# Moving the first scores of a decoder tile one slot ahead, with a new order of the work in a slot

**Profiler page.** How to read it: one execution, slowest core, us unless ns; L and a number is a source line. 1 busy time by engine, 2 the same in 40 slices (tenths; PEclk the granted TensorE clock), 3 DMA queues, 4 the chain that set the end, 5 groups by cost and what they waited for, 6 DMA issues and landing times. The chain is left out here.

```text
span 219.6 us, 6800 instructions
## 1 busy us (share of the span) xinstructions
PE 190.1 (87%) x2169; PEld 139.6 (64%) x2169; DVE 175.3 (80%) x599; ACT 116.2 (53%) x331; POOL 102.3 (47%) x173
## 2 busy tenths in 40 slices
PE   4968799999999999999999988688369899999920
PEld 1354475577577568568568556464139899999920
DVE  3237878898898898898999987759847999999950
ACT  2234545565565565565565555320036988888810
POOL 1034323743753653563463677725605244555560
PEclk9999999999999999999999999958957999999995
DMA  6632544654545685730321010100112133300100
GB/s 206 225 94 73 150 136 150 165 146 128 159 121 151 168 233 140 187 100 24 99 70 30 1 38 27 43 22 26 38 36 76 46 96 91 83 27 23 34 15 0
DMA packets 22594, 20.18 MB, mean 92 GB/s; under 512 B 4103, under 2 KB 17420, under 8 KB 22560
## 3 DMA queue, kind: packets, MB, share of 16 engines
q1 hardware_dynamic: 21024, 17.24, 27.7%
q0 software_dynamic: 1248, 2.12, 3.0%
q10 hardware_dynamic: 288, 0.39, 0.6%
HBM read 16.10 MB, written 4.10 MB: 92 GB/s over the span
## 5 line engine op out<-in xcount | busy, mean ns | idle before, releaser
L1422 POOL DMA_INDIRECT out<-res,xs x23 | 22.3, 970 | 23.0 <-issue 18.1
L1332 POOL TENSOR_SCALAR ve<-mv 128x1 f32<-128x1 f32 x32 | 6.1, 190 | 53.3 <-DVE mv L975 38.0
L956 DVE TENSOR_REDUCE sc_max<-ps_sc 128x16 f32<-128x1024 f32 x16 | 19.6, 1223 | 13.1 <-PE ps_sc L433 13.1
L810 ACT ACTIVATE kbd<-qkt,cst 128x128 f32<-128x128 f32 x64 | 20.4, 389 | 15.3 <-POOL qkt L1404 15.3
L727 PE MATMUL ps_sc<-w_sb,ht_sb 128*128 x184 | 24.4, 276 | 0.2 <-issue 0.2
L1415 POOL DMA_INDIRECT pages<-x,place_i x16 | 16.2, 1011 | 16.9 <-DVE place_i L1184 13.3
L433 PE MATMUL ps_sc<-kbd,qkt 32*64 32x256 f32 x256 | 21.1, 400 | 2.9 <-ACT kbd L810 2.6
L781 ACT ACTIVATE pbt<-ps_bt 128x512 f32<-128x512 f32 x32 | 17.5, 595 | 11.4 <-PE ps_bt L470 11.3
L727 PEld LDWEIGHTS ps_sc<-w_sb,ht_sb 128*128 128x128 f32 x184 | 22.4, 192 | 0.4 <-issue 0.4
L513 PE MATMUL ps_s<-kt_sb,xt 128*128 128x512 f32 x32 | 19.4, 689 | 1.4 <-DMA xt<-in_x_t 1.4
L963 DVE TENSOR_TENSOR sd_sb<-ps_sc,sc_max 128x1024 f32<-128x1024 f32 x16 | 19.3, 1209 | 0.1
(11 more groups left out here) (178 smaller groups left out, 457.7 us busy)
## 6 DMA issues: line engine op xcount, KB each, us to landing
x_and_scale<-in_x_and_scale SPq DMA_DIRECT2D x15, 320.0 KB, 3.7
near_sb<-in_w SPq DMA_DIRECT2D x8, 256.0 KB, 2.6
w_sb<-in_w SPq DMA_DIRECT2D x8, 256.0 KB, 4.4
pages<-blank SPq DMA_DIRECT2D x23, 65.0 KB, 3.2
xs<-pages SPq DMA_DIRECT2D x23, 65.0 KB, 1.8
xt<-in_x_t SPq DMA_DIRECT2D x16, 64.0 KB, 3.2
ct<-in_ctx_t SPq DMA_DIRECT2D x16, 64.0 KB, 2.0
mk<-in_mask SPq DMA_DIRECT2D x16, 64.0 KB, 2.1
```

Of the source, the lines that this page charges most:

```text
L810: mm = nc.scalar.activation(kbd[p.place][:, :, h, :], qkt[p.place][:, P:2 * P].rearrange("p (n k) -> p n k", n=2), ACT.Copy, scale=cst[:, ...
L956: nc.vector.tensor_reduce(sc_max[:, :], ps_sc[:, :].rearrange("p (h k) -> p h k", k=S), AX.X, ALU.max).then_inc(scmax_ready, 1)
L1422: pool.indirect_dma_start(out, bass.IndirectOffsetOnAxis(xs[done.index][:, D:D + 1].bitcast(U32), 0), res[done.place][:, :], None, bounds_ ...
```

**Timings so far.**

- time, median of 3 runs: 223.64 us (222.66 to 224.81)
- profiled execution: its time, and its span: 221.41 us, 219.6 us
- busy share of the span: PE, DVE, ACT, POOL: 87%, 80%, 53%, 47%
- PE busy, 40 to 100 us: 10.0 of each 10 us
- PE busy, 0 to 30 us and 140 to 170 us: 22.3 and 20.6 of 30 us
- DVE busy, 40 to 100 us: 8.0 to 8.9 of each 10 us
- largest scores (DVE L956), subtraction (DVE L963), mean: 1.22 us, 1.21 us
- PE product of the first values (L594): from its start to the next group's, in a full slot: 0.98 us
- root of a variance on POOL (L1332 and L1334), mean: 0.19 + 0.56 us
- page scatter on POOL (L1415), mean: 1.01 us
- granted TensorE clock, 10 to 140 us: full

**Computes.**

```python
# x, ctx (32, 64, 128); 16 heads of 8; 8 experts, hidden width 512
def attn(q, k, v):                       # k, v: 512 x 128, shared by all tokens
    scale = q[:, ::16].reshape(32, 512)  # one row of factors per sequence
    p = softmax(einsum('bsd,td->bst', q, k) * scale[:, None, :])
    return p @ v
x = layernorm(x + attn(x, k, v))
qh, kh = rope(heads(x @ Wq)), rope(heads(ctx @ Wk)); vh = heads(ctx @ Wv)
a = softmax(where(mask == 0, -1e4, qh @ kh.T / sqrt(8)))
x = layernorm(x + (a @ vh) @ Wo + bo)
p = softmax(x @ router_W + router_b)     # top-1 of 8 experts
x = layernorm(x + p[top] * (relu(x @ W1[top] + b1[top]) @ W2[top] + b2[top]))
```

**Change tried.** The score product, the scaling and the exponential of tile `a + 1` run in the slot of tile `a`. TensorE transposes the exponentials of `a` first in the slot, and its product with the values now stands ahead of `project_out(w)`. VectorE's order is new in every full slot: `subtract_largest(q)` is last, behind `first_sum(a)` and the rope of `p`. GpSimd takes the root of `a` in its own slot and the rope sum ahead of the root of `w`. The input tiles `xt` and `x_and_scale` are in three buffers and loaded two slots ahead. At the end of the pipeline the five scatters of the second batch run without a root between them, the last batch's ranks are counted before the expert stage, and the idle products are more by one in two slots.

```diff
@@ sync: loads, three buffers (AHEAD = 3) @@
-                    after = Tile(a.group + (a.place + 1) // 2, 1 - a.place)
-                    if not isinstance(after.index, int) or after.index < NT:
-                        load_first(after)
+                    if a.index == 0:
+                        load_first(Tile(0, 1))
+                    if a.index + 2 < NT:
+                        load_first(Tile(a.group + 1, a.place))
@@ tensor: full_slot, also for the last tile @@
-                if a.index != 1:
+                if a.index == 0:
                     keys_scores(a)
-                if a.index == 0:
                     keep_warm(1, ps_bt[:, 0:BANK])
                     keys_scores(Tile(0, 1))
-                if a.index == 1:
-                    keep_warm(1, ps_bt[:, 0:BANK])
+                transpose_p(a)
                 if q:
                     set_mask(q)
                 if p:
                     project_keys(p)
+                    if a.done < NT:
+                        keys_scores(Tile(a.done // 2, a.done % 2))
                 if q:
                     near_scores(q)
                 if c:
                     transpose_x2(c)
                 if q:
                     far_scores(q)
-                if a.index == 1:
-                    transpose_p(a)
                 if p:
                     transpose_x1(p)
                 if q:
                     values(q, c)
+                first_values(a)
                 if w:
                     project_out(w)
-                if a.index != 1:
-                    transpose_p(a)
...
-                first_values(a)
-                if r:
                     attend(r)
@@ tensor: the last two slots @@
-                    keep_warm(2, ps_bt[:, 0:BANK])
+                    keep_warm(3, ps_bt[:, 0:BANK])
...
-                    keep_warm(1, ps_bt[:, 0:BANK])
+                    keep_warm(2, ps_bt[:, 0:BANK])
+                    rank(NB - 1)
@@ tensor: expert_slot @@
-                if x and x.index == 0:
-                    rank(NB - 1)
@@ scalar: full_slot @@
-                first_exponentials(a)
-                if a.index == 1:
-                    copy_p(a)
+                if a.index == 0:
+                    first_exponentials(a)
+                copy_p(a)
+                if a.done < NT:
+                    first_exponentials(Tile(a.done // 2, a.done % 2))
...
-                if a.index != 1:
-                    copy_p(a)
                 if r:
                     exponentials(r)
+                if p:
+                    keys_by_head(p)
...
@@ vector: the reciprocal of the sums is apart from first_sum @@
+            def invert_sums(a):
+                dve.wait_ge(p_ready, a.done)
+                wait_before(dve, r1_ready, a)
+                nc.vector.reciprocal(p_inv[:, :], p_sum[:, :]).then_inc(pinv_ready, 1)
...
@@ vector: full_slot @@
+                if a.index == 0:
+                    scale_scores(a)
+                    negate_max(a)
+                if p:
+                    normalise1(p)
+                invert_sums(a)
                 if w:
                     sums_inverted(w)
-                if a.index != 1:
-                    scale_scores(a)
+                if a.done < NT:
+                    scale_scores(Tile(a.done // 2, a.done % 2))
                 if w:
                     attended(w)
-                if a.index != 1:
-                    negate_max(a)
...
-                if p:
-                    normalise1(p)
+                if a.done < NT:
+                    negate_max(Tile(a.done // 2, a.done % 2))
...
                 if q:
                     largest_scores(q)
                 if w:
                     second_sum(w)
-                if q:
-                    subtract_largest(q)
+                first_sum(a)
+                if p:
+                    rope_products(p)
                 if w:
                     second_moments(w)
                 if p:
-                    rope_products(p)
+                    swap_pairs(p)
                 if c:
                     add_router_bias(c)
-                if p:
-                    swap_pairs(p)
-                first_sum(a)
+                if q:
+                    subtract_largest(q)
@@ vector: the slot with w as its first tile @@
-                    normalise2(Tile((w.index - 1) // 2, (w.index - 1) % 2))
                     full_pages()
+                    normalise2(Tile((w.index - 1) // 2, (w.index - 1) % 2))
+                    other_pages()
+                    normalise2(w)
                     add_router_bias(c)
-                    normalise2(w)
-                    other_pages()
@@ gpsimd: slot @@
                     if p:
-                        root1(p)
                         mask_as_number(p)
                         add_out_bias(p)
                     if a.done == NT:
                         scatter(0)
...
+                    root1(a)
                     if p:
                         rope_sum(p)
                     if w:
+                        root2(w)
                         normalise2(w)
...
                 elif r:
-                    for t in range(BATCHES[1][0], BATCHES[1][0] + 3):
+                    for t in range(*BATCHES[1]):
                         scatter(t)
                     root2(w)
                 elif w:
                     root2(w)
-                    for t in range(BATCHES[1][0] + 3, BATCHES[1][1]):
-                        scatter(t)
```

More of the change, by code:

```diff
@@ L38 @@
 RING = 4
+AHEAD = 3
 ROW = D + 2
@@ L120, in decoder_kernel @@
         r_b = bias_bc[:, D:]
-        xt = [sb(f"xt{n}", [P, P]) for n in range(2)]
-        xs_in_sb = [sb(f"x_and_scale{n}", [P, D + T]) for n in range(2)]
+        xt = [sb(f"xt{n}", [P, P]) for n in range(AHEAD)]
+        xs_in_sb = [sb(f"x_and_scale{n}", [P, D + T]) for n in range(AHEAD)]
         xk = [both[:, 0:D] for both in xs_in_sb]
@@ L291, in decoder_kernel @@
         out_stored = [sem(f"out_stored{n}") for n in range(RING)]
-        xt_in = [sem(f"xt_in{n}") for n in range(2)]
-        x_in = [sem(f"x_in{n}") for n in range(2)]
+        xt_in = [sem(f"xt_in{n}") for n in range(AHEAD)]
+        x_in = [sem(f"x_in{n}") for n in range(AHEAD)]
         ident_in = sem("ident_in")
@@ L368, in load_first @@
             def load_first(a):
[L369 to L373, removed]
+                wait_before(sp, s_ready, a, AHEAD)
+                wait_before(sp, s_scaled, a, AHEAD)
+                wait_before(sp, r1_ready, a, AHEAD)
+                home = a.index % AHEAD
+                load(xt[home][:, :], x_t[:, bass.ts(a.index, P)], xt_in[home])
+                load(xs_in_sb[home][:, :], x_and_scale[bass.ts(a.index, P), :], x_in[home])
             def load_expert(e):
@@ L510, in keys_scores @@
             def keys_scores(a):
-                pe.wait_ge(xt_in[a.place], a.landed)
+                pe.wait_ge(xt_in[a.index % AHEAD], (a.index // AHEAD + 1) * 16)
                 wait_before(pe, s_scaled, a)
-                nc.tensor.matmul(ps_s[:, :], xt[a.place][:, :], kt_sb[:, :], start=True,
+                nc.tensor.matmul(ps_s[:, :], xt[a.index % AHEAD][:, :], kt_sb[:, :], start=True,
                                  stop=True).then_inc(s_ready, 1)
@@ L633, in full_slot @@
                     transpose_scores(r)
-                first_values(a)
-                if r:
                     attend(r)
             def slot(a, p, q, r, w, c):
-                if a and a.done < NT:
+                if a:
                     full_slot(a, p, q, r, w, c)
[L641 to L656, removed]
                 elif p:
@@ L833, in full_slot @@
                     copy_rank(0)
-                if p:
-                    keys_by_head(p)
-                if c and c.index == BATCHES[0][1]:
                     exp_logits(0)
             def slot(a, p, q, r, w, c):
-                if a and a.done < NT:
+                if a:
                     full_slot(a, p, q, r, w, c)
[L842 to L850, removed]
                 elif p:
@@ L929, in scale_scores @@
                 dve.wait_ge(s_ready, a.done)
-                dve.wait_ge(x_in[a.place], a.landed)
+                dve.wait_ge(x_in[a.index % AHEAD], (a.index // AHEAD + 1) * 16)
                 wait_before(dve, p_ready, a)
-                nc.vector.tensor_tensor_reduce(out=s_sb[:, :], in0=ps_s[:, :], in1=scale_bc[a.place],
+                nc.vector.tensor_tensor_reduce(out=s_sb[:, :], in0=ps_s[:, :], in1=scale_bc[a.index % AHEAD],
                                                scale=1.0, scalar=-3.0e38, op0=ALU.mult, op1=ALU.max,
@@ L1001, in normalise2 @@
                                         ALU.mult).then_inc(x2_ready, 1)
+            def invert_sums(a):
+                dve.wait_ge(p_ready, a.done)
+                wait_before(dve, r1_ready, a)
+                nc.vector.reciprocal(p_inv[:, :], p_sum[:, :]).then_inc(pinv_ready, 1)
             def first_sum(a):
```

(34 more changed lines are left out.)

**Forecast.** TensorE paced full slots at 7.94 us; the change would close a score-buffer loop of about 9.1 us. Full slots 12 us, slots 2 and 3 0.5 each, routing 2, less 1.5 and 1: about 12 more, 235.5 us (228 to 240, 8 in 10).

**After the run.** Change in run time: +6.2%.

| | before | after |
|---|---|---|
| time, median of 10 runs each | 222.52 us (220.60 to 225.48) | 236.60 us (234.35 to 239.23) |
| ratio after to before | | 1.0622, 95% interval 1.0562 to 1.0682 |
| profiled execution: time, span | 221.41 us, 219.6 us | 238.38 us, 236.6 us |

The kernel became 6% slower. The profiled execution of after is one of its longer ones: TensorE's mean granted clock was 0.939 of full speed in it, against 0.959 in the shortest of the ten (234.35 us).

The account below looks back on a forecast made before the run.

Parts of the forecast that it names:

- the full slots: Steady slots of the pipeline: 1.1 us more in each of some 11, 12 us together.
- The loop: Mask product, scores, maxima, subtraction, next mask product over the one score buffer: closes at about 9.1 us, against 7.94 us a slot.
- four terms: Maxima to subtraction's end 5.15 us, output projection's delay 0.6, mask to maxima 2.34, next tile's score product 1.06.
- the wait for the output projection: Output projection behind the 0.98 us product with the values: delays the sum VectorE needs by an estimated 0.6 us.
- TensorE's own work: TensorE's work in a full slot, 7.94 us before: the change removes none of it.
- The sum: All costs less all gains over the whole kernel: about 12 us more in all.
- the routing arithmetic: In front of the maxima in the last three slots: lengthens the chain between mask products, 2 us more.
- slots 2 and 3: Early pipeline slots with less work in them: lose about 0.5 us each.
- the two ends: Gains at the kernel's start and at the expert stage: perhaps 1 us and 1.5 us off.
- The first slots: Start of the pipeline, where the exponential comes earlier: perhaps 1 us gained.
- The five scatters without roots between them: Start of the expert stage: two roots of 0.75 us each no longer in between, 1.5 us gained.

**Why the prediction was right, and where its terms missed.**

**Right: the direction, the place and the mechanism.** The forecast was 235.5 us, 236.6 us were measured (222.5 us before). The main cause is the new order inside the full slots: it made a slot 8.93 us long instead of 7.94 us, and the stretch from the third to the last mask product 9.9 us longer (102.92 to 112.85 us). It closes a loop over the one buffer of the second attention's scores: mask product, scores, maxima, subtraction, next mask product. VectorE's subtraction now comes after the first sum, the rope products and the shuffle, the next tile's score product stands between mask and scores, and the output projection, which VectorE waits 0.70 us for, stands behind the product with the values. The loop was put at 9.1 us and took 8.93 us: 3.20 us from the mask to the maxima (3.40 forecast), 5.59 us from there to the end of the subtraction (5.75 forecast), 0.14 us to the next mask. (The forecast's four terms add up to 9.15 us, 1.2 us above 7.94; it went on with 1.1 us.) Before, there were 2.7 us of slack in this loop. Within the loop it is the wait for the output projection that decides, not the maxima, which have 0.70 us to spare; the forecast had estimated this delay at 0.6 us. The Trainium skill, "PSUM — Partial Sum Buffer", section "Specifications (TRN2)", gives 8 banks per partition, each of 512 float32 values; the kernel's six declared tensors fill them (two are of two banks), which agrees with there being one score buffer.

**Shown on the chip.** With only the mask product moved behind the key projection and the next tile's score product, which takes these two out of the loop, the changed kernel took 231.8 us and a slot 8.62 us; from the third to the last mask product it took 4.0 us less. With only the subtraction put last in the kernel before, the slot went from 7.94 to 8.20 us and the kernel to 226.6 us (ratio 1.020).

**Missed: that the loop is the only limit.** The prediction had TensorE's own work unchanged at 7.94 us a slot. In truth the new order also lengthened TensorE's row to about 8.5 us, hidden behind the loop (8.62 us with the mask product later, of which 0.16 us are the near scores' wait for it). Before, the 0.98 us product with the values stood between the transposed scores and the product of the second attention, while ScalarE took the exponentials; now TensorE waits for them (1.41 us from one group to the other). With the mask product later, the values back in that place, and the first sum and its root taken later on VectorE and GpSimd, the slot fell on to 8.33 us. The remaining 0.39 us is read from the trace, not isolated: mostly the wait for the second sum, which the transposes of the exponentials had covered, and the near scores' wait for the mask in front of them. The sum was not hurt by this miss, since the larger of two limits counts, but moving the mask product alone got back only 0.31 us of the 0.99 us.

**Missed: the routing arithmetic.** It was to add 2 us to the loop of the last slots. It did not lengthen the loop: the 13 steps from the third to the last mask product lost 9.9 us, less than the 12 us put on the full slots alone. Nine slots lost 1.0 us each, not eleven. In the kernel before the slots with routing were already longer (8.73, 8.22 and 8.09 us); after they are 8.94, 8.94 and 8.17 us, 1.0 us more in all. In the first of them:

```profile
119.92 0.41 PE L528 MATMUL ps_sc<-mb,ident_bf 64*64 64x512 bf16 x4 [0.29 <-DVE sd_sb L934]
...
123.83 1.22 DVE L927 TENSOR_REDUCE sc_max<-ps_sc 128x16 f32<-128x1024 f32 x1
...
127.50 1.21 DVE L934 TENSOR_TENSOR sd_sb<-ps_sc,sc_max 128x1024 f32<-128x1024 f32 x1
```

The routing pushes the maxima from 3.20 to 3.91 us behind the mask product. But from the maxima to the end of the subtraction it then takes 4.88 us instead of 5.59 us, as VectorE no longer waits 0.70 us for the output projection.

**Missed: slots 2 and 3, by the clock.** They were put at 1 us and cost 6.3 us in the profiled execution (15.67 to 21.98 us from the first to the third mask product). TensorE waits 1.25 us for the keys (19.6 to 20.9 us) and is busy 1.04 of the 2 us from 20 us on; at 23.5 us its granted clock falls to 0.50, that is 1.2 of 2.4 GHz, and stays there until 37 us. A wait of 1.64 us for the subtraction, at 26 us, comes after that fall. With one idle product in each of these two slots the clock stayed full and the stretch took 17.71 us: 2.0 us are the order of the work, with these two products, and 4.3 us the clock.

The forecast passed over an edit that bears on this. The kernel before has an idle product in slot 1, 1.02 us long, which the change takes out:

```profile
12.39 1.02 PE L425 MATMUL ps_bt<-idle_sb 128*128 128x512 f32 x2
```

No run puts this one back alone, so its share in the fall of the clock is not shown. It is also missing where only the mask product was moved, and there the clock fell to 0.50 too, but later and for a shorter time (1.00 up to 30 us, 0.50 from 32 to 34 us).

By the medians (233.6 us against 236.6 us, each with a kernel before at 222.5 to 222.9 us) the clock is worth about 3 us of the 14. The spread of the single times fell from 4.9 us (ten runs) to 1.3 us (four) with it.

**Missed: the two ends.** Together they were to give 2.5 us back. The first slots gave 0.24 us, with one idle product of 1.02 us fewer in them, and the end cost 1.0 us (83.05 to 84.05 us from the last mask product). The five scatters without roots between them did what was forecast: the read of the first page was issued 22.2 us after the last mask product, 24.0 us before. But TensorE came to that page later, 28.0 us after against 25.9 us before. In its fixed order the last two tiles' router products come first, and their norms now come later: on GpSimd their roots stand behind all five scatters (the first is ready at 173.32), and on VectorE the arithmetic of the full pages stands ahead of the norm, which starts at 173.85. Two idle products at 1.2 GHz (3.8 us) come after them. The kernel after:

```profile
174.24 0.47 PE L558 MATMUL ps_p<-cst,x 128*128 128x128 f32 x1 [2.70 <-DVE x L971]
...
174.71 16.43 SPq L416 DMA_DIRECT2D xs<-pages  x8
...
176.78 3.76 PE L428 MATMUL ps_bt<-idle_sb 128*128 128x512 f32 x4
...
180.59 0.31 PE L686 MATMUL ps_p<-cst,xs 128*128 128x128 f32 x1
```

and before:

```profile
156.51 0.33 PE L555 MATMUL ps_p<-cst,x 128*128 128x128 f32 x1 [1.84 <-DVE x L1000]
...
160.52 15.80 SPq L413 DMA_DIRECT2D xs<-pages  x10
...
162.44 0.45 PE L703 MATMUL ps_p<-cst,xs 128*128 128x128 f32 x1 [1.73 <-DMA xs<-pages]
```

With the added idle products and the early rank count taken out again (and one idle product added to each of slots 2 and 3), TensorE reached the page 26.9 us after the last mask product, but the stretch still took 83.97 us:

```profile
170.56 0.47 PE L558 MATMUL ps_p<-cst,x 128*128 128x128 f32 x1 [3.54 <-DVE x L976]
...
174.94 0.42 PE L689 MATMUL ps_p<-cst,xs 128*128 128x128 f32 x1
```

From the first page to the end it took 57.1 us, as before the change (57.2 us), where the changed kernel takes 56.0 us. So those two edits nearly cancel: 1.1 us lost ahead of the page, 1.05 us won behind it. That part also begins at another clock: without the edits it reached its upper level 2 us after the first page (at 177 us), in the changed kernel 0.4 us after it (at 181 us). Which share of the 1.05 us is the rank count's and which the clock's is not isolated. What the tail lost is the remaining 1.0 us by which TensorE reaches the page late, 26.9 against 25.9 us, behind router products that wait for their norm. That is read from the trace; no run puts the order of the roots or the norms there back alone.

**The sum.** Forecast were 12 + 2 + 1 - 2.5, about 12.5 us, rounded to 12; the profiled executions differ by 9.9 (full slots and routing) + 6.3 (slots 2 and 3) - 0.2 + 1.0 = 17.0 us, and with the clock kept up by 12.4 us. The mechanism was right, but that the total came so close is in good part luck: the terms put too high (the routing, the ends' gain) and too low (the clock) cancelled.

**What to carry to other kernels.**

Before work is moved ahead in a software pipeline, list the loops that run over each single buffer, and add up what every engine does in them in the new order: this kernel lost 1 us a slot to one of them. A product between two groups may be what covers another engine's work: without it TensorE waited for the exponentials here, and 1.41 us passed from the transposed scores to the next product, where 0.91 us had passed to the product between. An order tuned across five engines may not bear being put back in part (with the subtraction put back on VectorE and one root on GpSimd the kernel took 251 us). Also look at the filling slots of a pipeline: there the slower clock cost 4.3 us, and one idle product in each of two slots kept it away.

**What the runs showed of the hardware.**

The granted clock fell though TensorE's longest wait between its start-up (the first 5 us) and the fall was 1.25 us: in the profile after it read 1.00 from 20 to 22 us with TensorE busy 1.04 us of it, 0.87 in the next 2 us and 0.50 from 24 us. In the kernel before, waits of 1.03, 0.99 and 1.12 us (from 14.1, 18.8 and 25.9 us) left it full, and in the changed kernel with two idle products it stayed full though a wait of 1.23 us was left.

PE's busy share hides such losses. From 50 to 100 us it went from 10.0 to about 9.2 us in each 10 us, 8%, while a slot became 12% longer. The Trainium skill, "Trainium Kernel Development and Optimization", section "Performance Expectations", says that matmul busy time is a bad metric for how close a kernel is to roofline, because matmuls are pipelined, and names the busy share of weight loads as a good one. The pages agree in part: weight loads went from 64% to 60% of the span for the same work (139.6 and 141.5 us busy), which follows the longer span, while PE's busy time itself grew from 190.1 to 199.1 us with no work added but one idle product net (two more at the end, one fewer in slot 1); part of that growth is products that ran at the lower clock (the one with the values at 34 us took 2.08 us, in a full slot 1.16 us).
